# Ternary and second-layer weights fetched at other times, and the work of layers 1 and 2 put in another order

### What is the reference?

```python
# layer 1 attention: differential, 16 heads, two maps each; layer norm before
a = softmax(q @ k.T * 16**-0.5)            # 32 maps over heads of one token
a = a[first maps] - lam * a[second maps]; o = rms(a @ v) * (1 - LAM_INIT); x += o @ Wo.T + bo
# layer 1 mixer: a decaying mean of the context, one row for all tokens
mem = mean_t(w[t] * ctx[t]); y = (mem @ W_in.T + b_in) @ W_out.T + b_out
x += layernorm(layernorm(x) + y) * gamma + beta
# layer 1 feed-forward: ternary weights, 8-bit activations
def weight_quant(w):                       # gate, up, down: 4 MB each in f32
    s = 1 / clip(mean(abs(w)), EPS); return clip(round(w * s), -1, 1) / s
h = silu(q8(x) @ wq(gate).T) * (q8(x) @ wq(up).T)
x += q8(rms_norm(h)) @ wq(down).T
# layer 2: attention with rotary tables, cross attention with latent keys,
# and a feed-forward whose weight is the sum of 8 factors of 1 MB
x += softmax(rope(q) @ rope(k).T) @ v @ Wo.T + bo
x += (layernorm(x) @ sum_r(factors[r])) * 8**-0.5 + bias
```

### What was edited?

The gate weight (4 MB) gets another place and is fetched in layer 0, once the code steps there have freed it; small vectors of layer 1 are fetched there too. Layer 1 begins with the up weight; the down weight's transfer stays behind the value projection. The absolute sums go in 4 pieces a weight instead of 8 and write to another place, and sums, roundings, trims and summary products stand at other places in the streams. The feed-forward makes all gate products first, then all up products, and the down products by halves of the inner dimension. Layer 2's attention weights come in four tiles, fetched from within layer 1; its value product stands behind the first rotation, its softmax is one exponential a head with its own sum, scaled before the turn, and the heads come out turned. The factors are added by seven accumulating transfers for each half of the rows, issued by GpSimd, in place of its seven additions.

```diff
-    "l1x_b_in": (24832, [1, D]),
-    "l1f_gate": (8448, [P, DC * 2048]), "l1f_up": (16640, [P, DC * 2048]), "l1f_down": (0, [P, DC * 2048]),
-    "l2a_w": (0, [P, DC, 3 * D]), "l2a_wo": (6144, [P, DC, D]),
-    "l2x_wo": (16640, [P, 16, D]), "l2x_wuq": (8448, [96, 2, 2048]), "l2x_wukT": (12544, [P, 16, P]),
-    "l2x_wuv": (14592, [P, 2048]), "l2x_wqr": (25344, [96, 2, 1024]), "l2x_wdq": (27392, [P, DC, 192]),
-    "l2x_wkvc": (28160, [P, DC, P]), "l2x_wkr": (28672, [P, P]),
+    "l1f_gate": (16896, [P, DC * 2048]), "l1f_up": (8448, [P, DC * 2048]), "l1f_down": (0, [P, DC * 2048]),
+    "l2a_wq": (12544, [P, DC, D]), "l2a_wk": (14592, [P, DC, D]), "l2a_wv": (25344, [P, DC, D]), "l2a_wo": (27392, [P, DC, D]),
...
+            sp.dma_start(g.l1_lq, d["l1a_l"]).then_inc(g.l1_small_in, 16)
+            sp.dma_start(g.l1_decay[:, 0:1], d["l1x_decay"]).then_inc(g.l1_small_in, 16)
             load(sp, g, d, "l1x_win", "l1x_wout")
+            sp.wait_ge(s["step_used"], CHUNKS * len(DVE_STEPS))
+            sp.wait_ge(s["sign_used"], CHUNKS * len(ACT_STEPS))
+            load(sp, g, d, "l1f_gate")
             w = g.weight["l1a_w"]
...
         shifts(dve, link, 0)
-        shares(dve, link, 0)
         shifts(dve, link, 1)
...
+        shares(dve, link, 0)
         shares(dve, link, 1)
-        ternary.trims(dve, 0, [0])
+        ternary.means(dve, 1)
         dve.wait_ge(s["heads"], 1)
...
-        ternary.trims(dve, 0, [1, 2])
+        ternary.trims(dve, 0, [0, 1])
         dve.wait_ge(s["head_rstd"], 1)
...
-        x = g.x[:, 0, :]
-        link(dve.tensor_tensor(x, x, bo[:], ALU.add))
-        ternary.trims(dve, 0, [3])
-        ternary.means(dve, 1)
+        ternary.trims(dve, 0, [2, 3])
         add_rows(dve, g, Y, s["y"], s["x_done"], s["stats"])
...
-        keep_clock(pe, g, bank[7])
+        keep_clock(pe, g, bank[7], 6)
         pe.wait_ge(s["xn"], 1)
...
+        next(summary)
         rows_matmul(pe, K, xnT, w[:, :, D:2 * D]).then_inc(s["proj"], 1)
...
-        next(summary)
+        ternary.totals(pe, 0)
         pe.wait_ge(s["squares"], 2)
...
-        ternary.totals(pe, 0)
+        next(summary)
+        next(summary)
+        pe.matmul(HEADS[:, IN_BLOCK * H:], g.ident[:], dT[:, IN_BLOCK:, :].rearrange("p t h -> p (t h)"), start=True, stop=True)
         pe.wait_ge(s["squares"], 3)
...
-            for t in part if n == 0 else range(part.start, SLOTS):
+            for t in part:
                 for b in range(BLOCKS):
...
+            if n == 0:
+                ternary.totals(pe, 1)
         ins.then_inc(s["heads"], 1)
...
-        next(summary)
+        pe.wait_ge(s["bo_in"], 16)
+        for n, cols in enumerate(HALVES):
+            pe.matmul(Y[n][0:S, cols], g.ones[0:1, 0:S], bo[:, cols], start=True, stop=False)
         pe.wait_ge(s["o_out"], 1)
...
-        ternary.totals(pe, 1)
         pe.wait_ge(s["out_in"], 16)
...
-        halves_matmul(pe, Y, oT, wo, s["y"])
+        for n, cols in enumerate(HALVES):
+            rows_matmul(pe, Y[n][0:S, cols], oT, wo[:, :, cols], first=False).then_inc(s["y"], 1)
+    def scalar(act, summary, ternary):
         next(summary)
-    def scalar(act, summary, ternary):
+        ternary.abs_sums(act, 0, [0])
         act.wait_ge(s["xn_turned"], 1)
...
-        next(summary)
         act.wait_ge(s["lam_sum"], 1)
...
-        act.wait_ge(s["lam_exp"], 1)
-        ternary.abs_sums(act, 0, range(0, 6))
+        ternary.abs_sums(act, 0, [1, 2, 3])
+        ternary.abs_sums(act, 1, [0, 1, 2])
         exps(act, 0)
-        ternary.abs_sums(act, 0, range(6, 8))
-        ternary.abs_sums(act, 1, range(0, 2))
+        next(summary)
         exps(act, 1)
-        ternary.rounds(act, 0, range(0, 3))
         next(summary)
-        ternary.rounds(act, 0, range(3, 4))
-        ternary.abs_sums(act, 1, range(2, 4))
-        next(summary)
-        ternary.abs_sums(act, 1, range(4, 8))
+        ternary.abs_sums(act, 1, [3])
+        ternary.rounds(act, 0, range(4))
+        ternary.rounds(act, 1, [0])
         act.wait_ge(s["o_turned"], 1)
...
+        ternary.rounds(act, 1, [1, 2, 3])
...
-    PARTS, SUMS = 4, 8
-    PW, SW = DC * L1F_I // 4, DC * L1F_I // 8
+    PARTS = 4
+    PW = DC * L1F_I // 4
...
-        self.absolute = g.psum[:, 6:8, :].rearrange("p n f -> p (n f)")
+        self.first_in = {i: ctx.enter_context(nc.semaphore(f"l1t_{self.NAMES[i]}_first_in")) for i in (1, 2)}
+        self.last_in = [g.weight_in[f"l1f_{name}"] for name in self.NAMES]
+        g.l1_sems.update({f"ternary_first_{i}": sem for i, sem in self.first_in.items()})
+        self.absolute = g.l1_prod[:, 2048:2048 + self.PW // 2].bitcast(BF16)
...
-        ternary.trims(dve, 1, [1, 2, 3])
         for i in range(2):
...
-        for f in range(NF):
+        ternary.means(dve, 2)
+        ternary.trims(dve, 1, [1, 2, 3])
+        def hidden(f):
             cols = slice(f * FN, (f + 1) * FN)
...
-            dve.scalar_tensor_tensor(h[:, cols], bank[2 * f + 1][0:S, :], sm[:, 3:4], gated[f % 2], ALU.mult, ALU.mult).then_inc(s["hidden"], 1)
-            if f:
-                dve.wait_ge(s["scaled"], f)
-                link(dve.tensor_reduce(hm[:, 5 + f - 1:5 + f], scaled_h[:, cols.start - FN:cols.start], AXX, ALU.max, apply_absolute_value=True))
-            if f == 0:
-                ternary.means(dve, 2)
+            dve.wait_ge(s["ups"], f + 1)
+            dve.scalar_tensor_tensor(h[:, cols], bank[2 * f + 1][0:S, :], sm[:, 3:4], gated[f], ALU.mult, ALU.mult).then_inc(s["hidden"], 1)
+        def top(f):
+            dve.wait_ge(s["scaled"], f + 1)
+            link(dve.tensor_reduce(hm[:, 5 + f:6 + f], scaled_h[:, f * FN:(f + 1) * FN], AXX, ALU.max, apply_absolute_value=True))
+        hidden(0)
+        hidden(1)
+        top(0)
+        hidden(2)
+        hidden(3)
+        top(1)
+        ternary.trims(dve, 2, [2])
+        top(2)
         dve.wait_ge(s["square"], NF)
...
-        dve.wait_ge(s["scaled"], NF)
-        link(dve.tensor_reduce(hm[:, 5 + NF - 1:5 + NF], scaled_h[:, I - FN:I], AXX, ALU.max, apply_absolute_value=True))
+        top(3)
...
-            ternary.trims(dve, 2, (2 * n, 2 * n + 1))
+        ternary.trims(dve, 2, [3, 0, 1])
...
+        ternary.totals(pe, 2)
         pe.wait_ge(s["q"], 1)
...
-            cols = slice(f * FN, (f + 1) * FN)
-            if f == 2:
-                ternary.totals(pe, 2)
-                pe.wait_ge(tern_sems["means"], 3)
-            rows_matmul(pe, bank[2 * f][0:S, :], qT, tern_gate[:, :, cols])
-            if f == 0:
-                pe.wait_ge(tern_sems["tern"], 2 * PARTS)
-            rows_matmul(pe, bank[2 * f + 1][0:S, :], qT, tern_up[:, :, cols]).then_inc(s["up"], 1)
+            rows_matmul(pe, bank[2 * f][0:S, :], qT, tern_gate[:, :, f * FN:(f + 1) * FN]).then_inc(s["gates"], 1)
+        pe.wait_ge(tern_sems["means"], 3)
+        for c in range(DC):
+            pe.wait_ge(tern_sems["tern"], PARTS + c + 1)
+            for f in range(NF):
+                ins = pe.matmul(bank[2 * f + 1][0:S, :], qT[:, c, :], tern_up[:, c, f * FN:(f + 1) * FN], start=c == 0, stop=c == DC - 1)
+                if c == DC - 1:
+                    ins.then_inc(s["ups"], 1)
         for k, n in enumerate(INNER):
...
-        for at, cols in enumerate(HALVES):
-            for k, n in enumerate(INNER):
-                chunks = range(n * IC // 2, (n + 1) * IC // 2)
-                pe.wait_ge(tern_sems["tern"], (3 * PARTS - 2, 3 * PARTS)[k])
-                pe.wait_ge(s["hT"], k + 1)
+        for k, n in enumerate(INNER):
+            chunks = range(n * IC // 2, (n + 1) * IC // 2)
+            pe.wait_ge(tern_sems["tern"], (3 * PARTS - 2, 3 * PARTS)[k])
+            pe.wait_ge(s["hT"], k + 1)
+            for at, cols in enumerate(HALVES):
                 for c in chunks:
...
-            ins.then_inc(s["y"], 1)
+                if k == 1:
+                    ins.then_inc(s["y"], 1)
     def scalar(act):
         act.wait_ge(s["q_turned"], 1)
...
-        ternary.abs_sums(act, 2, range(6, 8))
         act.wait_ge(s["row_scales"], 1)
-        def squares(f):
+        for f in range(NF):
+            act.wait_ge(s["gates"], f + 1)
+            act.activation(gated[f], bank[2 * f][0:S, :], ACT.Silu, scale=sm[:, 2:3]).then_inc(s["gate"], 1)
+        ternary.rounds(act, 2, [2, 3])
+        for f in range(NF):
             act.wait_ge(s["hidden"], f + 1)
...
-        for f in range(NF):
-            act.wait_ge(s["up"], f + 1)
-            if f >= 2:
-                act.wait_ge(s["hidden"], f - 1)
-            act.activation(gated[f % 2], bank[2 * f][0:S, :], ACT.Silu, scale=sm[:, 2:3]).then_inc(s["gate"], 1)
-            if f:
-                squares(f - 1)
-            if f == 2:
-                ternary.rounds(act, 2, [2])
-        squares(NF - 1)
-        ternary.rounds(act, 2, [3, 0, 1])
+        ternary.rounds(act, 2, [0, 1])
...
+                attn_sync(sp)
                 summary_sync(sp)
-                attn_sync(sp)
```

(188 more changed lines are left out.)

75 lines of the change are left out of this document (37 added, 38 removed).

### What does the profiler show before the change?

One profiled execution on the slowest core, in us unless ns is written; L12 is line 12 of the kernel. 1 busy time (PEld: TensorE's weight loads), 2 busy tenths in 40 slices (PEclk: granted clock), 3 DMA queues, 4 the chain that ended last, 5 costly groups with the idle time before them and its releaser, 6 DMA issues. The chain is left out here.

```text
span 571.6 us, 7765 instructions; the slowest of 8 cores (564.8 to 571.6 us)
## 1 busy us (share of the span) xinstructions
PE 464.5 (81%) x2960; PEld 307.0 (54%) x2960; DVE 332.4 (58%) x731; ACT 259.6 (45%) x429; POOL 86.0 (15%) x52
## 2 busy tenths in 40 slices
PE   0899798799998978539716259888999979999885
PEld 0263244344444854338403143676778856978763
DVE  4989999999862654645285833644553046360114
ACT  2728395257866844534945600411577001561110
POOL 0525002530000000002012100002990000000000
PEclk9998789899999997755657677659999999899999
DMA  8761000000400609993000079968596079490000
GB/s 241 253 230 57 1 4 1 1 6 4 147 1 0 205 26 336 336 305 90 0 0 1 1 248 247 300 244 288 186 294 191 1 261 362 145 317 1 1 0 16
DMA packets 13253, 76.44 MB, mean 134 GB/s; under 512 B 4433, under 2 KB 5417, under 8 KB 8192
## 3 DMA queue, kind: packets, MB, share of 16 engines
q1 hardware_dynamic: 12800, 75.83, 41.0%
q10 hardware_dynamic: 416, 0.12, 0.1%
HBM read 75.51 MB, written 0.43 MB: 133 GB/s over the span
## 5 line engine op out<-in xcount | busy, mean ns | idle before, releaser
L822 PE MATMUL psum<-weights,l0f_ident 128*128 128x512 bf16 x225 | 55.6, 397 | 9.8 <-DVE weights L670 9.8
L670 DVE TENSOR_SCALAR weights<-weights 128x1024 bf16<-128x1024 bf16 (+1 forms) x115 | 50.2, 500 | 2.6 <-PE psum L822 2.1
L118 POOL TENSOR_TENSOR row_rstd<-row_rstd,const_mhalf 112x1 f32<-112x1 f32 x12 | 6.6, 548 | 275.8 <-DVE row_rstd L126 275.8
L901 ACT ACTIVATE l0f_signs<-weights,l0f_threshold 128x1024 bf16<-128x1024 bf16 (+1 forms) x45 | 45.6, 1098 | 1.9 <-PE psum L815 1.9
L901 ACT ACTIVATE weights<-weights,l0f_threshold 128x1024 bf16<-128x1024 bf16 x40 | 42.5, 1148 | 3.1 <-POOL weights L615 3.1
L822 PEld LDWEIGHTS psum<-weights,l0f_ident 128*128 128x128 bf16 x225 | 22.6, 101 | 39.6 <-DVE weights L670 13.4
L615 POOL TENSOR_TENSOR weights<-weights,l0f_rscale 128x1024 bf16<-128x1024 bf16 (+1 forms) x16 | 33.9, 2142 | 30.9 <-DVE l0f_rscale L693 30.9
L815 PE MATMUL psum<-l0f_signs,l0f_half_step 128*128 128x512 bf16 x85 | 22.8, 410 | 13.7 <-ACT l0f_signs L901 13.7
L1936 POOL TENSOR_TENSOR weights<-weights 128x2048 f32<-128x2048 f32 x7 | 31.7, 4534 | 11.1 <-DMA weights<-in_l2f_factors 10.7
L610 ACT COPY weights<-psum 128x512 bf16<-128x512 bf16 x33 | 25.7, 855 | 10.2 <-PE psum L599 10.2
L145 DVE TENSOR_TENSOR x_rows<-x_rows,psum 112x256 f32<-112x256 f32 x10 | 4.2, 421 | 44.6 <-PE psum L2017 19.2
(11 more groups left out here) (479 smaller groups left out, 963.2 us busy)
## 6 DMA issues: line engine op xcount, KB each, us to landing
weights<-in_l2f_factors SPq DMA_DIRECT2D x8, 1024.0 KB, 7.7
weights<-in_l1f_gate SPq DMA_DIRECT2D x2, 2048.0 KB, 12.7
weights<-in_l1f_up SPq DMA_DIRECT2D x2, 2048.0 KB, 24.0
weights<-in_l1f_down SPq DMA_DIRECT2D x2, 2048.0 KB, 22.1
weights<-in_l2x_wo SPq DMA_DIRECT2D x1, 4096.0 KB, 30.1
weights<-in_l3a_wo SPq DMA_DIRECT2D x1, 4096.0 KB, 23.3
weights<-in_l0a_w SPq DMA_DIRECT2D x1, 3104.0 KB, 17.4
weights<-in_l2a_w SPq DMA_DIRECT2D x1, 3072.0 KB, 12.8
```

What stands on the lines that cost most here:

```text
L670: dve.tensor_scalar(step[made % SLOTS][:, 0:width_of(q)].rearrange("p (k e) -> p k e", e=BLOCK), raw_blocks[:, blocks_of(q), :], least[k], ...
L822: ins = pe.matmul(code_sum[q % 2][:, c:c + 512], ident16[:], step[made % SLOTS][:, c:c + 512], start=False, stop=last)
L901: act.activation(sign[made % SIGN_SLOTS][:, 0:width_of(q)], raw_blocks[:, blocks_of(q), :].rearrange("p k e -> p (k e)"), ACT.Sign, bias=t ...
```

### How fast was the old version?

| what | value |
|---|---|
| median of 3 runs | 574.66 us |
| the profiled execution's own time | 573.36 us |
| its span, slowest core (cores 564.8 to 571.6) | 571.6 us |
| mean granted TensorE clock, slowest core | 0.872 of full |
| TensorE busy | 464.5 us, 81% |
| VectorE busy | 332.4 us, 58% |
| ScalarE busy | 259.6 us, 45% |
| GpSimd busy | 86.0 us, 15% |
| DMA, all queues | 76.44 MB, mean 134 GB/s |

### What happened to the run time?

Faster: a run takes 3.9% less time than it did.

The changed kernel takes 551.74 us, the median of 4 runs (550.05 to 556.75), against 574.55 us for the kernel before on the same chip: a ratio of 0.9613, 95% interval 0.9579 to 0.9646, or 23 us less by the medians. The prediction was 545 us, with 533 to 559 as its range. The profiled execution took 556.75 us; its slowest core spans 554.9 us at a mean granted clock of 0.899, and the eight cores lie between 538.6 and 554.9 us, where they lay between 564.8 and 571.6 before. Executions in which the cores of one die ran longer at a lower clock than those of the other are left out of all ratios.

The account below looks back on a forecast made before the run. It took layer 1 to be bound by a chain through all engines, with ScalarE's ternary work and transfers in it; 22 us there plus 9 in layer 2's attention gave 544 us, plus 1 for factor-chain waits: 545 us, range 533 to 559.

Parts of the forecast that it names:

- the early fetch of the gate weight: Layer 1: gate weight fetched in layer 0 ends traffic near 243 us, heads near 247 instead of 255: 8 us.
- 31 were forecast: Layer 1 and second layer's attention together: about 22 us and about 9 us less.
- The rest I expect unchanged.: Everything outside layer 1 and the second layer's attention, cross attention included, was expected to keep its time.
- The factor sums as the strongest way to a slower time: Second feed-forward: seven chained transfers compete with weight loads; 1 us charged, worst case over 35 us, about 580 us.
- Layer 1: 22 us forecast: Layer 1: shorter by about 22 us, from fetch, product order, absolute sums, spread product and feed-forward trims.
- moving the mixer's products ahead: Layer 1: summary products ran up to 269.64 us, head outputs ready at 262.2; moved ahead they give 7.5 us.
- the terms up to there: Layer 1: fetch 8 us, small loads and filler 2, summary products 7.5, absolute sums 3, less 2 for roundings.
- 2 forecast: Layer 1: a spread product that is ready earlier gives 2 us.
- 2 us lost forecast: Layer 1 feed-forward, hidden part: the later up products cost 2 us.
- 3.5 forecast: Layer 1 feed-forward: trims that no longer split the quantisation and the down products give 3.5 us.
- The second layer's attention: 9 us forecast: Layer 2 attention: weights fetched earlier and the value product behind the first rotation give 9 us up to the scores.
- the softmax, forecast as even: Layer 2 attention: about even, 16 small exponentials instead of four against one transposition less with its wait.

### Why was the prediction right in its direction and 7 us too low?

The kernel became 23 us faster (574.55 to 551.74 us, ratio 0.9613) where 545 us was forecast, with 533 to 559 us as the range. The main cause of the gain is that layer 1 shrank from 124.6 to 106.3 us and the second layer's attention from 46.1 to 31.5 us. Of these 33 us, 17 were shown by taking steps back: 8.7 us in layer 1 for the early fetch of the gate weight together with the mixer's products moved ahead, and 8.3 us in the attention for its weights fetched early. The main cause of the difference from the forecast is a step that it did not have: the cross attention grew from 73.3 to 84.5 us, because TensorE waits there for a small weight that stands in the queue behind a large one. Behind this wait stands a second limit, the chain of accumulating transfers that sums the eight factors of the second feed-forward, so that removing the first alone does not bring the forecast time. That the two stages together gave 33 us where 31 were forecast is in part luck: layer 1 gained 3.7 us less and the attention 5.6 us more, for reasons that have nothing to do with each other.

- **"The rest I expect unchanged."** This is the step that failed. The change gives the query-down weight of the cross attention the place of the query weight, so that it can be issued only behind the projections, and it stands in the queue behind a transfer of 4 MB. On the slowest core it lands 29.4 us after its issue; TensorE waits for it on all eight cores, 3.6 to 9.8 us against 0.71 before, and its products behind the wait run at a lower clock, 9.7 us for 24 of them instead of 5.4. With this weight alone issued ahead of the 4 MB, the stage took 73.3 us on all eight cores, exactly as in the kernel before. The new wait for the projections stands in the diff, and the page before has the large transfer's time to landing, so the wait could have been looked for:

```profile
weights<-in_l2x_wo SPq DMA_DIRECT2D x1, 4096.0 KB, 30.1
```

- **The factor sums as the strongest way to a slower time.** The forecast gave them 1 us, and 35 us as its worst case. The mechanism is real, the size of 35 us was not. In the changed kernel no core waits for them: the seven chained transfers take 60 to 65 us, where GpSimd's additions took 32, and land 9 to 14 us before their use. But with the query-down weight moved ahead, so that the cross attention was as short as forecast, the kernel kept its ratio (0.9609), because four of the eight cores then waited for the last accumulating transfer; their feed-forward took 12.4 to 22.0 us instead of 9.0, and the chain took 75 us on the worst core. So under the forecast's own assumption this term was 3 to 13 us on four cores, and not 1.
- **Layer 1: 22 us forecast, 18.3 measured.** The forecast gave 8 us to the early fetch of the gate weight (transfers over by 243 us, heads earlier), 7.5 us to moving the mixer's products ahead, and added them. They do not add. With both taken back layer 1 took 115.0 us; with the fetch alone 111.0, with the products alone 106.5, with both 106.3. So together they give 8.7 us and not 15.5, and the products moved ahead give nearly all of it by themselves, as both avoid the same thing: head products that run under saturated transfers. And the products moved ahead hold TensorE for 14.8 us ahead of the heads, of which the forecast charged nothing. The start of the output projection came 9.4 us earlier in the layer (63.4 to 54.0 us), where the terms up to there made 18.5 us.
- **What filled most of that hole:** the stages behind it were underrated. From the output projection to the turn of the quantised rows it gained 3.8 us (2 forecast), up to the hidden rows 1.1 us (2 us lost forecast), and in the down products 5.1 us (3.5 forecast). These three are read from the two traces; no run took them apart.
- **The second layer's attention: 9 us forecast, 14.6 measured.** The forecast step was right: it gave 9 us up to the scores, and the scores start 8.3 us earlier in the stage. With the four weights fetched late, but the new order kept, they start where they did in the kernel before (23.7 us into the stage), as the rotation again waits for the biases behind 4 MB; so the early fetch carries this gain, and the value product behind the first rotation gives nothing without it. What the forecast missed lies behind the scores: the softmax, forecast as even, took 4.1 us less up to the output product, and the output product 2.2 us less. The granted clock from the scores to the output product was 0.66 before and 1.00 after. What of the 4.1 us is the new form and what the clock was not separated.
- **Layer 0, not in the forecast, was 2 us longer.** It has the gate transfer beside its last stage, but the variants that keep this transfer there reach layer 1 at 211.8 to 213.8 us, against 211.8 before, so a cost of the transfer is not shown.

The Trainium skill, page "DMA: Bandwidth & Descriptors", section "Issuing engines are not separate DMA queues", says that transfers from the scalar, sync and gpsimd engines end up on the same 16 DMA engines and interleave. The trace agrees: a round of the factor chain takes 15 to 17 us beside the 4 MB weight, mostly 10 to 13 us beside the first weights of layer 3, and 6 to 7.5 us when the other queue is quiet.

### What carries over to other kernels?

When a place in memory is given to another tensor, read the new moment of its transfer and what stands ahead of it in the queue: a small weight behind a large one cost 8 to 11 us in its stage here. Then ask which limit comes next: issuing it first gave the stage its old length back, but not the time. Two changes that remove the same wait do not add up; ask of each what is left when the other is in. And on eight cores look at every core of a stage: removing that wait brought the median core from 547 to 537 us, and the slowest core, which is the time, stayed where the next limit held it.

### What did the runs show of the hardware?

The waits of 4 to 7 us that TensorE has in layer 1 "for nothing that the profile shows" are very likely waits for instructions; no run tests this by itself. They come in stretches with hundreds of small products, while the DMA engines are nearly full (a share of 0.88 from 234 to 243 us on core 6 of the changed kernel, and of 1.00 from 223 to 255 us in the kernel before). In the kernel before, on the slowest core, one packet of the instruction queue falls into each of the two stretches, here from 247 to 255 us:

```profile
q1 hardware_dynamic: 180, 2.69, 98.7%
q8 instruction: 1, 0.02, 1.1%
```

That 16 KB packet starts at 251.6 us and takes 1.4 us, and TensorE goes on at 254.5 us; the other starts at 237.3 us, and TensorE goes on at 239.5 us. A third, at 244.7 us, stands ahead of a wait of 1.4 us. With the mixer's products behind the heads, the second wait was 2.4 to 5.0 us with the gate weight fetched late, and 0.4 to 1.7 us with it fetched early, so that the transfers ended earlier. And with the gate transfer moved beside layer 0's last stage, such waits of 1.9 and 2.7 us appear there on two cores. The Trainium skill, page "Runtime: NRT & Kernel Launch", section "Instruction fetch mechanics", says that the sequencer fetches its next 16 KiB block over a DMA queue of its own, and calls the cost mostly hidden. The trace agrees with the size and the queue; if these are the waits, the cost is not hidden here, with 3.8 to 6.6 us for the first of these waits on each of the eight cores of the changed kernel.

The accumulating transfers keep the DMA engines busy without moving much. In the changed kernel they are nearly alone from 372 to 390 us on core 6. The columns are the stretch, its length, the busy us of TensorE, its weight loads, VectorE, ScalarE and GpSimd, the granted clock, the DMA share and GB/s:

```profile
372.00:390.00 18.00, 17.57 (x109) 13.52 (x108) 7.23 (x16) 3.54 (x7) 4.42 (x6) 0.81 0.88 147
```

The share is 0.88 at 147 GB/s, where 341 GB/s went with a share of 1.00 in layer 1 of the kernel before.
